# Filling TensorE's gaps ahead of the first scan, and replicating the first chunk from one queue

**Trace summary.** The page is one execution under the profiler, slowest core; times in us unless marked ns, Lnnn a source line. Parts: engine busy times, 40 slices in busy tenths (PEclk is TensorE's granted clock), DMA queues, the critical chain, the costliest instruction groups (busy, mean ns, idle before and its releaser), DMA issues.

```text
span 539.2 us, 5989 instructions
## 1 busy us (share of the span) xinstructions
PE 491.1 (91%) x1698; PEld 182.5 (34%) x1698; DVE 478.0 (89%) x231; ACT 480.4 (89%) x713; POOL 417.0 (77%) x191
## 2 busy tenths in 40 slices
PE   6497779899999999999999999999999998887975
PEld 4262234233232333333333323233333332221333
DVE  4639999999999999999999999999999999977811
ACT  4459979999999999999999999999999997998855
POOL 2216769788898979797988989897979797857642
PEclk9858879999999999999999999999999999898999
DMA  4357462808364554728191826465463728050000
GB/s 133 89 121 192 100 173 47 210 19 192 90 153 140 133 161 100 193 66 227 35 226 34 210 82 157 137 137 146 106 168 72 201 50 217 17 141 16 20 21 30
DMA packets 30528, 64.20 MB, mean 119 GB/s; under 512 B 6296, under 2 KB 8096, under 8 KB 30496
## 3 DMA queue, kind: packets, MB, share of 16 engines
q1 hardware_dynamic: 30112, 63.30, 46.9%
q10 hardware_dynamic: 384, 0.52, 0.4%
HBM read 9.27 MB, written 4.19 MB: 25 GB/s over the span
## 4 chain that ended last, share of the span: by engine, by line
DVE 50%; issue 25%; PE 8%; POOL 8%; ACT 6%; ACTq 1%; DMA 1%; DVEq 0%; SPq 0%; POOLq 0%
DVE state L701 30%; DVE driven L690 17%; POOL state L319 5%; ACT decay L405 2%; DVE t L681 2%; DVE x L670 1%; PE side L865 1%; PE side L855 1%; ACTq L196 1%; PE y_ps L837 1%; DMA consts<-cols 1%; POOL drive_in L306 1%; PE side L822 1%; PE side L884 1%; POOL drive_in L311 1%
## 5 line engine op out<-in xcount | busy, mean ns | idle before, releaser
L319 POOL TENSOR_TENSOR state<-state,C_rep 128x2048 f32<-128x2048 f32 (+1 forms) x68 | 291.0, 4283 | 55.5 <-DVE state L701 55.5
L701 DVE TENSOR_TENSOR_SCAN state<-decay,driven 128x2048 f32<-128x2048 f32 (+1 forms) x68 | 283.3, 4167 | 2.2 <-ACT decay L405 0.5
L405 ACT ACTIVATE decay<-rep,neg_a 128x510 f32<-128x510 f32 (+1 forms) x272 | 166.1, 685 | 0.0
L690 DVE SCALAR_TENSOR_TENSOR driven<-side,consts,rep 128x2048 f32<-128x2048 f32 (+1 forms) x68 | 151.7, 2231 | 15.5 <-PE side L822 6.2
L822 PE MATMUL side<-u,consts 128*128 128x512 f32 (+1 forms) x136 | 73.1, 621 | 6.1 <-ACT rstd_f L425 3.6
L837 PE MATMUL y_ps<-state,gather 128*32 128x512 f32 (+1 forms) x544 | 69.3, 583 | 4.2 <-POOL state L319 4.0
L855 PE MATMUL side<-x2r,w1c 128*128 128x512 f32 (+1 forms) x136 | 62.6, 599 | 8.8 <-POOL x2r L325 5.5
L884 PE MATMUL side<-hid,w2c 128*128 128x512 f32 (+1 forms) x136 | 57.7, 567 | 0.0
L472 ACT ACTIVATE hid<-side,bias 128x512 f32<-128x512 f32 (+1 forms) x68 | 44.7, 662 | 13.7 <-PE side L855 12.0
L804 PE MATMUL side<-xr,conv_d 128*128 128x512 f32 (+1 forms) x102 | 46.3, 592 | 0.1
L822 PEld LDWEIGHTS side<-u,consts 128*128 128x128 f32 x136 | 24.2, 200 | 51.8 <-issue 28.8
(11 more groups left out here) (124 smaller groups left out, 614.1 us busy)
## 6 DMA issues: line engine op xcount, KB each, us to landing
rep<-drive_in SPq DMA_DIRECT2D x240, 128.0 KB, 2.4
C_rep<-c_sb SPq DMA_DIRECT2D x60, 256.0 KB, 4.7
xf<-xT SPq DMA_DIRECT2D x15, 256.0 KB, 3.7
xb<-xT SPq DMA_DIRECT2D x15, 256.0 KB, 3.8
outT<-ob SPq DMA_DIRECT2D x15, 256.0 KB, 2.7
rep<-drive_in SPq DMA_DIRECT2D x24, 64.0 KB, 2.0
C_rep<-c_sb SPq DMA_DIRECT2D x8, 128.0 KB, 2.7
consts<-cols SPq DMA_DIRECT2D x1, 512.0 KB, 5.3
```

The source lines that it names most:

```text
L319: g.tensor_tensor(h, h, wide(C_rep[:, c % 2, i], c).unsqueeze(1).broadcast_to([P, JS, width(c)]), ALU.mult).then_inc(s_gate, 1)
L405: last = a.activation(starts(groups(decay[:, n % DECAYS], c)[:, j]), starts(wide(rep[:, c % 2, j], c)), ACT.Exp, scale=neg_a[:, JS * i + j ...
L690: v.scalar_tensor_tensor(groups(driven, c), wide(side[SPREAD_BANK[i]], c).unsqueeze(1).broadcast_to([P, JS, width(c)]), col("bB")[:, i:i + ...
L701: v.tensor_tensor_scan(state[:, n % STATES, 0:size], decay[:, n % DECAYS, 0:size], driven[:, 0:size], 0.0, ALU.mult, ALU.add).then_inc(s_s ...
```

**Timings so far.**

- median of 3 runs: 539.65 us
- the profiled execution, time and span: 540.99 us, 539.2 us
- VectorE (DVE) busy: 478.0 us, 89%
- ScalarE (ACT) busy: 480.4 us, 89%
- TensorE (PE) busy: 491.1 us, 91%
- GpSimd (POOL) busy: 417.0 us, 77%
- mean granted TensorE clock: 0.961

**Reference program.**

```python
xn = layernorm(x)
u  = silu(xp[:, :-2]*conv_w[0] + xp[:, 1:-1]*conv_w[1] + xp[:, 2:]*conv_w[2])   # xp: xn padded by one token
B, C = split(u @ W_bc + b_bc)
dt = softplus((u @ W_dt + b_dt) @ W_dtp + b_dtp)
h[t] = exp(A*dt[t]) * h[t-1] + B[t]*xn[t]*dt[t]        # for each of 128 features and 16 states
x  = x + sum_over_states(C[t]*h[t]) + xn*Dcoeff
h1 = gelu(layernorm(layernorm(x)) @ q(w1).T + b1)
out = x + layernorm(h1) @ q(w2).T + b2
```

**Patch.** A function `keep_busy(n)` puts n products of a matrix of constants with itself into TensorE's program, at seven places ahead of the first scan (17 products in all); their result goes to a part of `driven` that later work overwrites. TensorE's program starts when that matrix is filled, and waits for `center` in the first front_center. All 16 replications of chunk 0 are issued by SyncE; the load of chunk 1 goes behind the constants, and the load of chunk 3 behind the replication. The order of steps at the start and at the end of the programs of all five engines is another; the loop over the middle chunks is the same.

```diff
--- before.py
+++ after.py
@@ -219,8 +219,7 @@
                 sp.wait_ge(s_dtx, c + 1)
                 wait(sp, s_decay, UNITS * (c - 1))
                 wait(sp, s_drive, UNITS * (c - 1))
-
-                for j in range(JS if c else JS // 2):
+                for j in range(JS):
                     replicate_group(sp, c, j)
 
             def spread_C(c):
@@ -236,13 +235,13 @@
                 sp.dma_start(tokens(outT, c), wide(ob[:, c % 2], c)).then_inc(s_out[c % 2], 16)
 
             load_front(0)
-            load_front(1)
             sp.dma_start(dtw[:, :], dt_rows).then_inc(s_consts, 16)
             sp.dma_start(consts[:, 0:FIRST_COLS], cols[:, 0:FIRST_COLS]).then_inc(s_consts, 16)
             sp.dma_start(consts[:, FIRST_COLS:], cols[:, FIRST_COLS:]).then_inc(s_weights, 16)
+            load_front(1)
             load_front(2)
+            replicate(0)
             load_front(3)
-            replicate(0)
             spread_C(0)
             load_front(4)
             replicate(1)
@@ -254,11 +253,11 @@
                 load_back(s - 1)
                 spread_C(s)
                 replicate(s + 1)
+            spread_C(LAST)
             store(12)
             load_back(LAST - 1)
-            spread_C(LAST)
+            store(LAST - 3)
             load_back(LAST)
-            store(LAST - 3)
             store(LAST - 2)
             store(LAST - 1)
             store(LAST)
@@ -338,16 +337,16 @@
                 g.tensor_tensor(wide(ob[:, c % 2], c), wide(ob[:, c % 2], c), wide(t1, c), ALU.add).then_inc(s_ob, 1)
 
             front_scale(0)
-            front_scale(1)
             time_step(0)
             time_z(0)
+            front_scale(1)
+            front_scale(2)
             time_step(1)
             time_z(1)
-            front_scale(2)
             gate(0, 0)
-            front_scale(3)
             gate(0, 1)
             gate(0, 2)
+            front_scale(3)
             gate(0, 3)
             time_step(2)
             for s in range(1, n_chunks - 1):
@@ -365,15 +364,15 @@
                 if live(s - 2):
                     result(s - 2)
             gate(LAST, 0)
+            gate(LAST, 1)
             back_scale(LAST - 1)
-            gate(LAST, 1)
             gate(LAST, 2)
             gate(LAST, 3)
+            result_base(LAST - 1)
             result(LAST - 2)
-            result_base(LAST - 1)
+            result_base(LAST)
             back_scale(LAST)
             result(LAST - 1)
-            result_base(LAST)
             result(LAST)
 
         @block.scalar
@@ -387,11 +386,6 @@
                 a.activation(neg_a[:, :], col("Alog"), ACT.Exp).then_inc(s_act, 1)
                 act.wait_ge(s_act, 1)
                 a.activation(neg_a[:, :], neg_a[:, :], ACT.Copy, scale=-1.0).then_inc(s_act, 1)
-
-            def replicate_first_chunk():
-                act.wait_ge(s_dtx, 1)
-                for j in range(JS // 2, JS):
-                    replicate_group(act, 0, j)
 
             def decays(c, i):
                 n = UNITS * c + i
@@ -497,34 +491,33 @@
             front_square(0)
             front_copy(0)
             front_rstd(0)
-            front_square(1)
-            front_copy(1)
-            decay_rates()
             act.preload_act_table_set(SILU)
             silu(0)
             act.preload_act_table_set(EXP_LN)
+            decay_rates()
+            softplus(0)
+            front_square(1)
+            front_copy(1)
+            copy_C(0)
             front_rstd(1)
-            softplus(0)
-            copy_C(0)
-            replicate_first_chunk()
             front_square(2)
             act.preload_act_table_set(SILU)
             silu(1)
+            front_copy(2)
             act.preload_act_table_set(EXP_LN)
+            front_rstd(2)
             softplus(1)
             decays(0, 0)
-            front_copy(2)
-            front_rstd(2)
             decays(0, 1)
+            decays(0, 2)
             front_square(3)
             front_copy(3)
-            decays(0, 2)
-            copy_C(1)
             decays(0, 3)
-            front_rstd(3)
             act.preload_act_table_set(SILU)
             silu(2)
             act.preload_act_table_set(EXP_LN)
+            front_rstd(3)
+            copy_C(1)
             for s in range(1, n_chunks - 1):
                 if live(s - 2):
                     copy_sums(s - 2)
@@ -552,24 +545,24 @@
                 if live(s + 3):
                     act.preload_act_table_set(EXP_LN)
                     front_rstd(s + 3)
+            copy_sums(LAST - 2)
+            mean_square(LAST - 2)
             decays(LAST, 0)
             decays(LAST, 1)
-            copy_sums(LAST - 2)
-            mean_square(LAST - 2)
+            tail_rstd(LAST - 2)
+            back_square(LAST - 1)
             decays(LAST, 2)
-            tail_rstd(LAST - 2)
+            back_rstd(LAST - 1)
             decays(LAST, 3)
-            back_square(LAST - 1)
-            back_rstd(LAST - 1)
             act.preload_act_table_set(GELU)
             gelu(LAST - 1)
             squares(LAST - 1)
             copy_sums(LAST - 1)
+            back_square(LAST)
             mean_square(LAST - 1)
-            back_square(LAST)
             act.preload_act_table_set(EXP_LN)
+            back_rstd(LAST)
             tail_rstd(LAST - 1)
-            back_rstd(LAST)
             act.preload_act_table_set(GELU)
             gelu(LAST)
             squares(LAST)
@@ -708,8 +701,8 @@
             quantise_round()
             quantise_back()
             gains()
+            finish_constants()
             drive(0, 0)
-            finish_constants()
             scan(0, 0)
             for s in range(1, n_chunks - 1):
                 drive(s - 1, 1)
@@ -735,13 +728,13 @@
             drive(LAST, 0)
             scan(LAST, 0)
             clamp(LAST - 2)
+            residual(LAST - 1)
             drive(LAST, 1)
-            residual(LAST - 1)
             scan(LAST, 1)
             drive(LAST, 2)
             scan(LAST, 2)
+            drive(LAST, 3)
             tail_scale(LAST - 2)
-            drive(LAST, 3)
             scan(LAST, 3)
             residual(LAST)
             clamp(LAST - 1)
@@ -752,11 +745,16 @@
         @block.tensor
         def _(pe):
             mm = nc.tensor.matmul
-            pe.wait_ge(s_dve, SETUP_CENTER)
+            pe.wait_ge(s_pool, POOL_FILLS)
 
             def take(bank_read):
                 if bank_read:
                     pe.wait_ge(*bank_read)
+
+            def keep_busy(n):
+
+                for _ in range(n):
+                    mm(driven[:, 0:P], avg_d[:, :], avg_d[:, :], start=True, stop=True)
 
             def dt_product():
                 pe.wait_ge(s_consts, 32)
@@ -785,6 +783,8 @@
                 last.then_inc(s_pe, 1)
 
             def front_center(c, bank_read):
+                if c == 0:
+                    pe.wait_ge(s_dve, SETUP_CENTER)
                 pe.wait_ge(s_xf[c % 2], half(c))
                 take(bank_read)
                 mm(wide(side[1], c), center[:, :], wide(xf[:, c % 2], c),
@@ -885,32 +885,39 @@
                               start=(k == 0), stop=(k == HC - 1))
                 last.then_inc(s_second, 1)
 
+            keep_busy(4)
             front_center(0, None)
+            keep_busy(1)
             front_var(0, None)
             dt_product()
+            keep_busy(2)
+            convolve(0, None)
+            keep_busy(1)
+            pre(0, (s_u, 1))
             front_center(1, (s_xc, 1))
-            convolve(0, None)
+            keep_busy(2)
+            fill_C(0, (s_abs, 1))
+            weight_totals()
+            keep_busy(1)
             front_var(1, (s_lnf, 1))
-            pre(0, (s_u, 1))
-            weight_totals()
-            fill_C(0, (s_abs, 1))
+            skip_term(0)
             front_center(2, (s_xc, 2))
+            keep_busy(4)
             convolve(1, (s_c, 1))
-            skip_term(0)
-            spread_B(0, 0, (s_lnf, 2))
+            front_var(2, (s_lnf, 2))
             pre(1, (s_u, 2))
             constant_products()
-            fill_C(1, (s_abs, 2))
-            front_var(2, (s_drive, 1))
+            spread_B(0, 0, (s_lnf, 3))
             front_center(3, (s_xc, 3))
-            spread_B(0, 1, (s_lnf, 3))
+            spread_B(0, 1, (s_drive, 1))
             spread_B(0, 2, (s_xc, 4))
+            sum_states(0, 0)
+            convolve(2, (s_abs, 2))
+            spread_B(0, 3, (s_drive, 3))
             front_var(3, (s_drive, 2))
-            sum_states(0, 0)
-            spread_B(0, 3, (s_drive, 3))
-            convolve(2, (s_c, 2))
+            fill_C(1, (s_u, 3))
             spread_B(1, 0, (s_lnf, 4))
-            pre(2, (s_u, 3))
+            pre(2, (s_c, 2))
             sum_states(0, 1)
             for s in range(1, n_chunks - 1):
                 sum_states(s - 1, 2)
@@ -943,12 +950,12 @@
                 tail_mean(s - 1, latest((s - 1, s_sumsc, 1, 1)))
                 if live(s + 2):
```

(8 more changed lines are left out.)

**Effect.** New time over old: 0.9911, so faster.

| | before | after |
|---|---|---|
| median | 538.94 us (4 runs, 536.51 to 540.38) | 533.25 us (4 runs, 533.0 to 534.03) |
| the profiled execution, time and span | 540.99, 539.2 us | 533.0, 531.2 us |
| first scan starts | 37.75 us | 28.88 us |
| VectorE, ScalarE, TensorE busy | 478.0, 480.4, 491.1 us | 477.4, 480.6, 484.4 us |

The ratio is 0.9911, 95% interval 0.9883 to 0.9939: faster by 0.9%, about 4.8 us. The medians of four and four runs differ by 5.7 us; in 19 more runs the kernel before had a median of 537.53 us, 4.3 us above the change, and a lowest of 536.37. The two profiled executions differ by 8.0 us, more than the medians, because the one of the kernel before, at 540.99 us, was longer than all those runs.

What follows compares the result with a forecast made beforehand. VectorE, one scan following another, was taken to set the time from about 38 to 510 us. From 539.65 us, 5 for the start and 2 for the tail were taken off: 532.6 us, range 529.0 to 537.5.

Steps and rivals of the forecast that it cites:

- That a gain at the start reaches the end: Scans from about 38 to 510 us: VectorE, busy 315.10 of 320.00 us between 80 and 400, carries the gain to the end.
- The start: Up to the first scan: ScalarE issues no transfers, first scan between 31 and 35 us, taken as 32.5; gain about 5 us.
- The clock: Products of constants before the first scan: ready at 28 us if the filling keeps TensorE's clock up, at 32 if not.
- The tail: Last chunk: centring and variance moved ahead bring x2r some 3 us earlier; second of the chunk before leaves about 2 us.
- The way to a slower result that the forecast named: First full chunk: the single queue delivers late, VectorE starves and the clock stays at half; then about 541 us.

**Why the forecast held in its size, and where a step failed.**

The forecast was 532.6 us with a range of 529.0 to 537.5; the kernel takes 533.25 (before 538.94). It gave "faster by over 1%" the highest chance, and the gain was 0.9% by the ratio (interval 0.6 to 1.2%), just inside "within 1%". That the time came within 0.7 us of 532.6 is in part luck: the forecast took off 7 us from a median of three runs, 539.65 us, while 19 more runs of the kernel before had 537.53 us and the gain on these is 4.3 us. A base 2.1 us too high and a gain 2.7 us too large all but cancel.

**The main cause of the gain is that ScalarE no longer issues transfers ahead of the first scan, together with the new order at the start, in which the replication for the first chunk (16 transfers that copy its inputs for the scans) starts early enough for one queue.** With half of the replication put back on ScalarE and all else of the change kept, the kernel took 541.15 us instead of 533.25: 7.9 us, more than the whole gain. ScalarE issued for 5.1 us, the front of the second chunk stood behind it, TensorE idled 5.9 us and worked on at a lowered clock, and VectorE waited 12.7 us for the products of constants. With the one queue alone in the old order the kernel took 536.16 us against 537.15 for the kernel before beside it (ratio 0.9965), since 16 issues in a row, begun at 18.7 us, made VectorE wait 8.6 us for replicas, and the last work on the constants (1.5 us) came behind that wait. In the change the issues begin at 14.65 us and that work is done during the wait. So one half alone wins 0.35%, the other half alone (new order, split issuing) loses 0.5%, and both together win 0.9%. The small products and the new tail, which the change also has, measured nothing: 533.21 us without the products, 532.80 with the old tail. Two things stay open: no run takes single steps of the new order back, so what each is worth is read from traces only; and the split issuing was put ahead of the root for the second chunk's layer norm, where the kernel before had it behind, so the 7.9 us are its price at that place.

**That a gain at the start reaches the end** held. In all seven profiled kernels the time from the first scan to the end of the span is 500.4 to 502.3 us (before 539.2 - 37.75 = 501.45, after 531.2 - 28.88 = 502.3), whatever the start was. In the middle VectorE, with its scans, sets the time: it is busy 315.10 of 320 us there in both kernels.

**The start, put at about 5 us (first scan at 32.5 us, between 31 and 35),** was mis-sized in the trace and about right in the median. The first scan came at 28.88 us, 8.9 us earlier in these two profiles; two more kernels with this order of the start had it at 30.7 and, without the small products, 31.0 us. Three parts of the sum were set too late: silu of the second chunk at 20.4 us, not 23; the constants ready at 25.9 us, not 28 or 32; the replication started at 14.65 us, not 16. The 37.75 us that it started from came from a profiled run of 540.99 us, where the kernel before had a median of 537.5 us over 19 more runs. With 501 us from the first scan to the end and 1.8 us between span and time, 537.5 us put its usual first scan near 34.7 us, and 533.25 us the change's near 30.5 (estimates from these figures): a gain of about 4 us. So both ends of the sum were too late, the one read from an unusually slow execution and the one forecast, and their difference came out about right.

**The clock, on which the forecast let 4 us of the start depend,** did stay up for the constants (29.03 to 36.07 us at 0.50 before, where the forecast read 28.18; 22.09 to 25.80 us at 1.00 after). But the small products aren't why. Without them the constants ran at full clock too and the kernel took 533.21 us; put into the kernel before by themselves they left the time as it was (ratio 1.0002). TensorE there still waits 3.2 us for ScalarE and its clock still falls to 0.50, though in that profile it was up again for all but the first group of the constants' products (1.77 us, then 0.95, 1.03 and 1.14). What goes with the clock in the seven profiles is the gap ahead of this work: in the four without one the clock was 1.00 for all of the constants' products, and in the three where TensorE had idled 4.6, 3.2 and 5.9 us it fell to 0.50 as work resumed. The gap is gone because silu comes early; that this alone keeps the clock is read from these profiles and wasn't tried by itself. The Trainium skill, in TensorE: Matmul & The Clock Gate, Part 1, gives the array two states, 1.2 GHz when idle or cold and 2.4 GHz when busy; the rows at 0.50 and 1.00 agree.

**The tail, put at 2 us,** failed. The step said that the last chunk's centring and variance, moved ahead, bring its x2r (the normalised input of the last feed-forward) 3 us nearer and that 2 us remain. The first half held: x2r of the last chunk came 12.1 us after the last scan instead of 15.6, and its first products 15.1 us after instead of 16.4. The second didn't: with the old tail put back, the kernel took 532.80 us against 533.25, no slower. What the step left out is the other end of the same reordering. ScalarE now copies and squares sums of another chunk before it makes the last chunk's decays, and a scan waits 2.5 us for them; in two profiles with the same clock the new tail wins 1.4 us behind the last scan and gives 1.0 us back ahead of it. In the profile of the change the clock fell as well at the very end, to 0.86 from 520 to 525 us and 0.66 from 525 to 528, and the last products, those of the second feed-forward matrix, took 2.98 us instead of 1.89.

**The way to a slower result that the forecast named,** a single queue that delivers late, didn't come about here: after its second scan the changed VectorE had no wait up to 100 us that shows. But it is real: in the old order late replicas are just what held the first scan.

One queue against two: the Trainium skill, in DMA: Bandwidth & Descriptors, Rules for kernel authors, says that spreading transfers over issuing engines gains no bandwidth and saves issue time only. The traces agree on the issue time: 8 issues each on two engines took 5.1 and 5.4 us, 16 on one took 11.1. On the rate they differ, as long as issuing is what limits it: from 22 to 24 us the DMA engines moved 204 GB/s in the kernel before, with the transfers of two issuers, and 103 GB/s in the change. They also show the price: a second issuer cost 5.1 us on the engine for which TensorE and VectorE waited.

**What to carry to other kernels.**

An engine that issues transfers stands still for what is behind them in its program; before splitting replication over two issuers, look at what that engine's next instruction releases, as half the replication here cost 7.9 us when ScalarE issued it. A single issuer pays in full only if its input is ready early: move the work that releases it ahead first, and read from the trace whether the replicas or the other input land last. A gap of TensorE is better closed by removing the wait than by filling it with products, which changed no median here, neither when taken out nor when put in alone. And a profile is one execution: set its time beside the median before reading a gain from two profiles, as here 8.9 us at the start stood for about 4 (the estimate above).

**What was unexpected of the hardware.**

At the very start TensorE is slow, at about half speed by the durations, for a time that differs between executions of the same instructions. The change and the same kernel with only its tail put back have the same instructions there. The same product at 4.7 us, in the timelines of the change:

```profile
4.73 0.71 PE L796 MATMUL side<-sq_f,avg_d 128*128 128x256 f32 x2
...
7.47 1.53 PE L804 MATMUL side<-xr,conv_d 128*128 128x256 f32 x6 [0.86 <-POOL xr L299]
```

and of the change with the old tail:

```profile
4.60 1.22 PE L796 MATMUL side<-sq_f,avg_d 128*128 128x256 f32 x2
...
7.86 2.90 PE L804 MATMUL side<-xr,conv_d 128*128 128x256 f32 x6
```

1.7 and 1.9 times the duration, and in both the granted clock is shown as 1.00 from 0 to 8 us: the column doesn't show this first stretch, the durations do. Products got fast at 4.7 us in the one and between 12 and 14 us in the other, and the first scan moved by 1.8 us. Without the small products they were still slow at 12.4 us (1.91 us for front_center of chunk 1, against 1.02 in the change). Over the seven profiled kernels there is a pattern: with the small products TensorE was fast by 4.6, 4.7 and 5.6 us in three of four (in the last of these it fell back at about 8.6 us), and without them it was still slow after 8.6 us in all three. Whether the filling makes the early case more frequent stays open: one profile each can't tell, and the medians (533.25 and 533.21 us) show nothing of it.
